# A new order of the opening stage of a cross-attention and feed-forward kernel: ctx 1 before x 1, and with it the order of four engines

## The edit

No instruction is added or taken away; six orders change.

- SyncE issues ctx[1] ahead of x[1]. The transfer of ctx[3], which waits until ctx[1] has been halved, and those behind it in the queue can be issued earlier.
- `combine_c` is cut into `halve_c` and `fold_c`. VectorE halves ctx[1] behind `stats1(0)`, while GpSimd makes `rstd` of x[0] (the "power"), and folds it directly behind `combine_x(0)`; `stats1(1)` comes after that.
- TensorE does k and v of ctx[1] (first half) ahead of the spectrum of x[1], and q of x[1] behind all of k and v.
- ScalarE copies the spectrum of ctx[1] ahead of `normalise(1)`, does the first two copies of k and v 1 ahead of `normalise(2)` and the spectrum of ctx[2] ahead of `normalise(3)`.
- GpSimd does `bias_kv(0)` ahead of `layer_rstd(2)`, so `halve(2)` stands directly behind `layer_rstd(2)`.
- VectorE rounds the first weight matrix behind `combine_g(0)` and not ahead of `choose(0)`; `part_b1` moves behind `copy_g_spectrum(0)`.

```diff
@@ sync
             sp.wait_ge(s["c_in0"], 16)
+            sp.dma_start(ctx_in[:, 1], ctx_v[:, 1]).then_inc(s["c_in1"], 16)
             sp.dma_start(res[:, 1], x_v[:, 1]).then_inc(s["x_in1"], 16)
-            sp.dma_start(ctx_in[:, 1], ctx_v[:, 1]).then_inc(s["c_in1"], 16)
@@ tensor
-            spectra(1, 1)
             kv_spectrum(1, 0)
             kv_spectrum(1, 1)
-            q_spectra(1, 0)
+            spectra(1, 1)
             kv_spectrum(1, 2)
             kv_spectrum(1, 3)
+            q_spectra(1, 0)
             q_spectra(1, 1)
@@ scalar
             copy_spectra(0, 1)
+            copy_spectra(1, 0)
             normalise(1)
-            copy_spectra(1, 0)
+            copy_kv(1, 0)
+            copy_kv(1, 1)
             normalise(2)
             copy_spectra(1, 1)
-            copy_kv(1, 0)
             sum_weights(0)
-            copy_kv(1, 1)
             sum_weights(1)
             copy_kv(1, 2)
             copy_kv(1, 3)
+            copy_spectra(2, 0)
             normalise(3)
-            copy_spectra(2, 0)
@@ vector
-            combine_c(0)
+            halve_c(0)
+            fold_c(0)
             dve.wait_ge(s["x_in0"], 16)
             stats1(0)
+            halve_c(1)
+            normalise_early()
+            combine_x(0)
+            fold_c(1)
             dve.wait_ge(s["x_in1"], 16)
             stats1(1)
-            normalise_early()
-            combine_x(0)
-            combine_c(1)
@@ vector
             scale_weights()
-            quantise_weights(0)
             choose(0)
...
             combine_g(0)
+            quantise_weights(0)
             quantise_weights(1)
+            copy_g_spectrum(0)
             part_b1()
-            copy_g_spectrum(0)
@@ gpsimd
             layer_rstd(0)
             layer_rstd(1)
-            layer_rstd(2)
             pool.wait_ge(s["bkv_made"], 1)
             bias_kv(0)
+            layer_rstd(2)
             halve(2)
             fold(2)
```

More of the change, by code:

```diff
@@ L944, in fold_finely, with halve_c @@
                 dve.tensor_tensor(fold[:, 1], half[:, 2], half[:, 3], ALU.add).then_inc(made, 1)
-            def combine_c(n):
+            def halve_c(n):
                 dve.wait_ge(s[f"c_in{n}"], 16)
@@ L952, in combine_c, with fold_c @@
                 dve.tensor_tensor(c_half[:, 2:4, :], ctx_in[:, n, 0:2, :], ctx_in[:, n, 2:4, :], ALU.subtract).then_inc(s["c_half_made"], 1)
+            def fold_c(n):
                 if n == 0:
```

## What the kernel has to compute

```python
q = layernorm(x) @ Wq.T + bq ;  k = ctx @ Wk.T + bk ;  v = ctx @ Wv.T + bv
corr = irfft(rfft(q) * conj(rfft(k))).mean(over the 16 columns of a head)   # along the 512 rows
weights, delays = top_k(corr, 6) ;  w = softmax(weights)
out = sum over the 6 delays of w * (v shifted by delay)
x = x + out @ Wo.T + bo
h = gelu(bitlinear(layernorm(x), w1, b1)) ;  x = x + bitlinear(h, w2, b2)
# bitlinear: rows rounded to 8 bits, weights to -1, 0, 1 by their mean absolute value
```

## Where the time went without the edit

| | |
|---|---|
| profiled execution | 149.76 us, of which the span from first to last instruction is 148.2 us |
| busy time in the span | PE 137.3, DVE 122.4, ACT 94.2, POOL 85.1 us |
| PE busy by stage | 15.76 of the first 20 us; 35.00 from 20 to 55; 34.78 from 55 to 90; 51.76 of the last 58.2 |
| ACT busy by stage | 7.45 / 19.16 / 13.78 / 53.82 us |
| granted TensorE clock | 1.00 to 90 us, 0.99 after it |

### Its profile

The page is one execution under the profiler, slowest core; times in us unless marked ns, Lnnn a source line. Parts: engine busy times, 40 slices in busy tenths (PEclk is TensorE's granted clock), DMA queues, the critical chain, the costliest instruction groups (busy, mean ns, idle before and its releaser), DMA issues.

```text
span 148.2 us, 2497 instructions
## 1 busy us (share of the span) xinstructions
PE 137.3 (93%) x737; PEld 94.7 (64%) x742; DVE 122.4 (83%) x316; ACT 94.2 (64%) x188; POOL 85.1 (57%) x152
## 2 busy tenths in 40 slices
PE   6769979999999999999999998999899699999881
PEld 2444679566936487667777884668467456666770
DVE  1759997999999989344978799998999989798971
ACT  4023695696632315122223957999999999999980
POOL 3025229978903850599490262995980574938681
PEclk9999999999999999999999999999999999999998
DMA  4999999900980079000000039106476899989933
GB/s 153 314 346 358 385 349 373 258 9 0 159 124 0 0 112 170 10 1 2 0 7 0 0 71 156 20 4 122 83 113 131 155 199 157 219 169 195 203 111 106
DMA packets 30321, 19.80 MB, mean 134 GB/s; under 512 B 17122, under 2 KB 29283, under 8 KB 30308
## 3 DMA queue, kind: packets, MB, share of 16 engines
q1 hardware_dynamic: 26084, 15.45, 38.6%
q0 software_dynamic: 4224, 4.19, 19.6%
HBM read 9.40 MB, written 2.10 MB: 78 GB/s over the span
## 4 chain that ended last, share of the span: by engine, by line
PE 54%; ACT 20%; issue 10%; DMA 5%; POOL 4%; DVE 3%; SPq 1%; POOLq 0%; ACTq 0%; DVEq 0%
PE psum L487 16%; PE psum L500 9%; PE psum L431 9%; PE psum L590 7%; DMA wkv<-in_wkv_t 5%; ACT prod L840 4%; ACT x_f L840 4%; ACT wf L831 4%; ACT xq L821 3%; PE psum L514 3%; PE psum L603 3%; PE psum L474 2%; ACT xn L813 2%; ACT xc_and_least L805 2%; POOL hr L1433 1%
## 5 line engine op out<-in xcount | busy, mean ns | idle before, releaser
L487 PE MATMUL psum<-wkv,c_f 128*128 128x512 f32 x56 | 25.4, 594 | 0.0
L742 ACT COPY kv_f<-psum 128x512 f32<-128x512 f32 x16 | 9.4, 585 | 20.7 <-PE psum L487 17.0
L1212 DVE TENSOR_REDUCE hmax<-wf 128x1 f32<-128x1025 f32 x16 | 19.4, 1217 | 1.7 <-ACT wf L831 1.6
L649 PE MATMUL psum<-w2q,kv_f 128*128 128x256 f16 x128 | 16.5, 273 | 1.7 <-ACT kv_f L852 0.7
L621 PE MATMUL psum<-w1q,xq_t 128*128 128x512 f16 x64 | 16.4, 379 | 1.4 <-issue 1.4
L831 ACT ACTIVATE wf<-psum,xdeq 128x1024 f32<-128x1024 f32 x16 | 17.6, 1118 | 0.0
L487 PEld LDWEIGHTS psum<-wkv,c_f 128*128 128x128 f32 x56 | 10.3, 190 | 10.2 <-issue 10.0
L649 PEld LDWEIGHTS psum<-w2q,kv_f 128*128 128x128 f16 x128 | 11.9, 98 | 5.9 <-DMA kv_f<-kv_f 1.3
L500 PE MATMUL psum<-wq,x_f 128*128 128x256 f32 x64 | 15.1, 381 | 0.0
L603 PE MATMUL psum<-wo,out_t 128*128 128x256 f32 x64 | 14.8, 382 | 0.0
L590 PE MATMUL psum<-fold_signal,out_f 128*128 128x256 f32 x64 | 14.7, 381 | 0.0
(11 more groups left out here) (166 smaller groups left out, 317.8 us busy)
## 6 DMA issues: line engine op xcount, KB each, us to landing
ctx_in<-in_ctx SPq DMA_DIRECT2D x4, 512.0 KB, 7.5
res<-in_x SPq DMA_DIRECT2D x4, 512.0 KB, 7.4
res<-bo_all POOLq DMA_DIRECT2D x4, 512.0 KB, 7.2
res<-b_all POOLq DMA_DIRECT2D x4, 512.0 KB, 6.0
out<-res SPq DMA_DIRECT2D x16, 128.0 KB, 2.3
wf<-in_w_t SPq DMA_DIRECT2D x1, 1024.0 KB, 8.5
wf<-in_w_t SPq DMA_DIRECT2D x2, 512.0 KB, 10.4
wkv<-in_wkv_t SPq DMA_DIRECT2D x1, 512.0 KB, 7.2
```

The lines of the kernel that those rows point to most:

```text
L487: mm = pe.matmul(bank(K_BANKS + ft), c_f[:, c, ft * P:(ft + 1) * P], wkv[:, c, :], start=(c == 0), stop=(c == NC - 1))
L649: mm = pe.matmul(psum[:, Y_BANKS + t % 2, 0:D], hq_t[:, t % HQ, k, :], w2q[:, k, :], start=(k == 0), stop=(k == NK - 1))
L1212: dve.tensor_reduce(hmax[:, j:j + 1], hid_and_least[j], AX.X, ALU.max, apply_absolute_value=True).then_inc(s["hmax_made"], 1)
```

## A guess before measuring

TensorE was taken to bound the kernel, with VectorE as good as on the path up to `turn_g(0)`. 2.12 lost less 0.66 won is 1.46; 149.76 + 1.46 = 151.22, median 0.09 above: 151.3 us; range 149.0 to 152.1.

## On the chip

Run time went down by 0.58%.

The changed kernel takes 149.25 us in the median of 18 runs (148.40 to 151.07), beside 150.00 us (149.53 to 150.81) for the kernel before on the same chip. The ratio is 0.9942, 95% interval 0.9922 to 0.9962: 0.87 us won, with 0.57 to 1.17 as its interval. A ratio here, and what is worked out from it, compares only executions within 1.5% of the fastest of their kernel, while a median takes all. The forecast was 151.3 us, slower; what came is its first rival, 149.2 us. The profiled execution took 148.88 us, its span is 147.3 us, 0.9 shorter than before.

What follows compares the result with a forecast made beforehand.

Steps and rivals of the forecast that it cites:

- first rival: At `x_fold` of x[1], GpSimd's halving doesn't delay VectorE's additions: 0.66 us won, 149.2 us; chance 0.29.
- TensorE, -0.7: At the spectrum of ctx[1], TensorE begins at 18.6 instead of 19.32 us, still waiting for the first copy of `x_f`.
- VectorE's chain: VectorE's steps up to `choose(0)`: 2.3 later, 1.3 later by the bias, 1.98 saved by the moved rounding; 0.66 us earlier.
- GpSimd is there first by some 0.07: After x[1] is normalised, GpSimd's halving of ctx[2] begins 0.07 us before VectorE's first `x_fold` is due.
- X: The moment when ScalarE has normalised x[1], which both GpSimd and VectorE wait for; forecast at 23.3 us.
- if VectorE is first, the halving slips in behind the first `x_fold`: Argument for one delay only at `x_fold` of x[1], since GpSimd's lead is only 0.07 us; chance 0.08.
- held once: Rival at `x_fold` of x[1]: one addition delayed by 1.05 us, 0.39 lost, 150.2 us; chance 0.08.
- held in part: Rival at `x_fold` of x[1]: VectorE delayed by only 0.4 to 0.9 us, 149.6 to 150.1 us; chance 0.08.
- VectorE is not held: Rival at `x_fold` of x[1]: small GpSimd operations never held VectorE; 0.66 us won, 149.2 us; chance 0.29.
- The hold, 2.12: Both `x_fold` additions of x[1] wait for GpSimd's two halvings of ctx[2]; VectorE loses 2.12 us.
- All behind it moves by the same: No step behind `turn_g(0)` has its own clock, so all shift by the 1.46 us lost there.
- The forecast's own case: GpSimd's halvings of ctx[2] delay both `x_fold` additions of x[1]: 1.46 us lost, 151.3 us; chance 0.46.

Runs made afterwards that it cites:

- e10: Changed kernel with VectorE's fold of ctx[1] put behind the statistics of x[1]: 149.99 us, ratio 0.9995 to the kernel before.
- e5: Kernel before with only the first weight rounding moved behind combining g, and splitting b behind the copy of g's spectrum: 150.24 us, ratio 0.9999.
- c1_changed: The changed kernel timed once more, as it is, beside later runs: 149.43 us, ratio 0.9958 to the kernel before.
- e3: Changed kernel with GpSimd's bias of k, v 0 put back behind the power for x[2]: 152.88 us, ratio 1.0074 to the kernel before.
- e4: Changed kernel with the first weight rounding put back ahead of choosing the peaks: 156.56 us, ratio 1.0301 to the kernel before.
- e1: Changed kernel plus a small clearing (128x80) on VectorE between its wait for normalised x[1] and its first addition: 149.51 us, ratio 0.9951 to the kernel before.
- e9: Changed kernel plus a 32-element statistic on VectorE between its wait for normalised x[1] and its first addition: 153.39 us, ratio 1.0208 to the kernel before.
- e7: Changed kernel plus a 128x256 statistic on VectorE between its wait for normalised x[1] and its first addition: 153.65 us, ratio 1.0213 to the kernel before.
- e2: Changed kernel with GpSimd's halving of ctx[2] put ahead of its power for x[2]: 152.64 us, ratio 1.0121 to the kernel before.
- e6: Changed kernel with TensorE's spectrum of x[1] put back ahead of the first two k, v spectra of frame 1: 154.16 us, ratio 1.0249.

## Review

### Why the forecast was wrong

- **TensorE, -0.7: right.** Measured -0.62, from the same cause (0.32 us left for the copy of `x_f`). e10 gives it back and with it the gain, e5 has all the room on VectorE and no gain without it. So the 0.87 us (0.63 by c1's ratio) are this term, as far as the runs can tell.
- **VectorE's chain: right.** x[1] normalised at 22.99 (forecast 23.3, with x[0] landing 0.5 earlier in this execution) and at 23.48 in c1_changed, the bias wait gone, the choice of the peaks earlier by 0.95 in the first profile and by 0.44 in c1_changed (forecast 0.66). It only has to keep pace: e3 and e4 show that without the moved bias and the moved rounding it doesn't.
- **"GpSimd is there first by some 0.07": this step failed.** The runs showed VectorE's addition first, at X + 0.02, the power at X + 0.07 and held to 1.51, so the halving at X + 2.13, when both `x_fold` had begun (X + 1.42 and X + 2.03). The step rested on two starting times, 0.08 for GpSimd and 0.10 for VectorE, a lead of 0.02 for the power. The 0.10 was not VectorE's answer to an event: in the earlier trace rows its instruction before ended only at 20.61 + 0.38 = 20.99, 0.02 ahead of the event. A VectorE that stands waiting starts after 0.02 (22.99 to 23.01), and not later than 0.04 in the other seven traces. The step also took 1.02 us for the power, while the earlier trace rows show 1.52 and 1.45 wherever it met `x_half`; with either of these the halving would have come behind the first `x_fold` in the forecast's own sum. Even with the times as forecast GpSimd would hardly have won: a lead of 0.04 was not enough in e1, one of 0.06 was in e9.
- **What the rivals missed:** "if VectorE is first, the halving slips in behind the first `x_fold`" left out that GpSimd's power is then held by 0.5 us and its halving comes after VectorE's work. In the traces in which GpSimd wakes at X with the power either both `x_fold` were held (e7, e9) or neither (the others); "held once" and "held in part" were not seen. "VectorE is not held" has the right time, 149.2, but not for the reason it gave: a long GpSimd operation does hold VectorE, and here VectorE was spared because it came first by 0.05 us. That its time was met is in part luck.
- **The hold, 2.12: right in size** (2.10), had it come. **"All behind it moves by the same": wrong.** The forecast's own case takes 153.4 us (e9), not 151.3, since a VectorE that is late runs into GpSimd's next bias (0.88) and TensorE's clock falls behind its wait (1.62), a cost that the forecast put at nothing. This lay outside the range.

The Trainium skill's rule in "SBUF — State Buffer", section "Who interferes with whom", says that the one that issues first has the shared ports for its whole length. e9 and e2 agree with it for 128x512 operations, in both directions: additions of VectorE held to 1.72 and 1.75, a halving of GpSimd held to 1.77. It also names tensor_scalar and casts of VectorE among those that can contend; `wdeq` (1.05 for 0.17) and the cast of b (0.93 for 0.19) agree. The power differs: it was held by an addition (1.51), but in e7 an addition begun 0.30 us behind it ran at its usual 0.67.

### What to carry to other kernels

Where two engines wake on the same event and share a port, don't settle by hundredths of a us who is first: read each start from a row in which that engine stood waiting, take both orders as the cases, and cost each to its end. A cost on an engine that is just in time is not a sum of durations: ask what it runs into next (here a bias on GpSimd), and what TensorE's clock does behind the wait. A move that wins nothing alone can be what lets another one win; undo each part by itself before calling one useless.

### What was not expected of the hardware

- The order of recorded starts does not tell who has the ports when they lie close: the power that started 0.04 us ahead of VectorE's addition was held (1.53), one that started 0.06 ahead was not (1.01). That the power reads its operands some 0.05 us behind its recorded start would explain both, and also why it holds nobody for long; this was argued and not tested. In both runs the addition is recorded as starting before VectorE's instruction ahead of it has ended (22.92 + 0.12 in e1, 23.52 + 0.19 in e9), so these leads are differences of records, not of the moments at which either engine reads.
- Behind TensorE waits of 1.50, 1.69, 1.93 and 2.74 us (e2, e9, e6, e4) the granted clock fell below 1.00 for the matmuls that followed (the 16 products of one spectrum took 1.08 us more in e2 and 1.73 in e4), so that the wait and the slower matmuls behind it came to about twice the wait in e2, e4 and e9; behind the 1.41 us of e3 it did not.
- The length of the wait alone does not decide it. Near 117 us TensorE waits for a transfer ahead of L649. In the changed kernel's first profile it kept its clock behind that wait, in e1 it lost it behind one that was hardly longer, and shorter than the 1.41 of e3:
```profile
116.77 1.05 PE L649 MATMUL psum<-w2q,kv_f 128*128 128x256 f16 x8 [0.98 <-DMA kv_f<-kv_f]
...
116.81 1.78 PE L650 MATMUL psum<-w2q,kv_f 128*128 128x256 f16 x8 [1.03 <-DMA kv_f<-kv_f]
```
The first line is the changed kernel's, the second e1's. In c1_changed (a wait of 1.21), e3 (1.25) and e4 (1.25, at 123 us) the clock fell there too, and these four executions took 150.58, 151.52, 153.35 and 157.00 us, each above the median of its kernel. What decides whether it falls is not shown.
